# Attention scores of the four-layer transformer on two 64-row halves of TensorE, two key blocks per exponential, and a new order of the later work

**Profile.** One profiled execution on the slowest core, in us unless ns is written; L12 is line 12 of the kernel. 1 busy time (PEld: TensorE's weight loads), 2 busy tenths in 40 slices (PEclk: granted clock), 3 DMA queues, 4 the chain that ended last, 5 costly groups with the idle time before them and its releaser, 6 DMA issues. The chain is left out here.

```text
span 697.9 us, 16045 instructions; the slowest of 8 cores (693.8 to 697.9 us)
## 1 busy us (share of the span) xinstructions
PE 617.4 (88%) x5871; PEld 524.7 (75%) x5871; DVE 520.5 (75%) x1432; ACT 337.8 (48%) x741; POOL 276.6 (40%) x387
## 2 busy tenths in 40 slices
PE   3998798467898898999999999999999999789788
PEld 2897575236776796788899787889987879557668
DVE  5557686877898798888579998885999735784453
ACT  2233546023465655766445577654467534265331
POOL 6612481221585416666103475740157430352000
PEclk9999999799999999999999999999999999999999
DMA  7400000002051000001041000002300012700220
GB/s 199 134 1 1 1 1 1 0 0 99 1 154 60 17 11 15 15 2 32 1 119 66 25 16 15 3 31 69 116 28 28 2 32 91 271 3 2 88 94 6
DMA packets 13286, 32.31 MB, mean 46 GB/s; under 512 B 2917, under 2 KB 6143, under 8 KB 13082
## 3 DMA queue, kind: packets, MB, share of 16 engines
q1 hardware_dynamic: 13210, 31.28, 14.5%
HBM read 31.21 MB, written 0.07 MB: 45 GB/s over the span
## 5 line engine op out<-in xcount | busy, mean ns | idle before, releaser
L1975 ACT ACTIVATE probs_block<-psum 128x512 f32<-128x512 f32 x136 | 78.5, 599 | 62.7 <-PE psum L1606 52.3
L2498 DVE TENSOR_REDUCE negmax<-psum 128x2 f32<-128x1024 f32 (+3 forms) x104 | 87.1, 847 | 15.6 <-PE psum L1579 6.5
L1239 POOL TENSOR_TENSOR q_shift<-ident,negmax 64x256 fp32r<-64x256 f32 x104 | 66.8, 642 | 75.5 <-issue 42.7
L1226 POOL TENSOR_TENSOR rot_sin<-rot_sin,rope 128x256 f32<-128x256 f32 x80 | 63.0, 787 | 66.2 <-DVE rot_sin L2471 64.8
L1631 PEld LDWEIGHTS psum<-v_ones,probs_block 128*64 128x64 f32 x2176 | 67.4, 138 | 10.2 <-issue 6.4
L1631 PE MATMUL psum<-v_ones,probs_block 128*64 128x65 f32 x2176 | 73.6, 224 | 1.2 <-ACT probs_block L1975 0.7
L1227 POOL TENSOR_TENSOR rot_cos<-rot_cos,rot_sin 128x256 f32<-128x256 f32 (+1 forms) x88 | 65.1, 740 | 6.9
L2486 DVE TENSOR_TENSOR q_parts<-rot_cos,q_parts 64x256 fp32r<-64x256 f32 (+1 forms) x112 | 58.6, 523 | 9.1 <-ACT q_parts L1967 7.0
L1599 PE MATMUL psum<-q_parts,k_high 128*128 128x512 f32 x136 | 59.9, 441 | 2.5 <-ACT probs_block L1975 1.5
L1569 PE MATMUL psum<-k_high,q_parts 128*128 128x512 f32 (+3 forms) x208 | 54.2, 343 | 8.4 <-DVE negmax L2498 5.8
L1606 PE MATMUL psum<-q_shift,k_low 128*128 128x512 f32 x136 | 57.4, 422 | 3.2 <-POOL q_shift L1239 3.2
(11 more groups left out here) (385 smaller groups left out, 1564.3 us busy)
## 6 DMA issues: line engine op xcount, KB each, us to landing
stream<-in_expert_w SPq DMA_DIRECT2D x32, 384.0 KB, 3.4
stream<-in_expert_w SPq DMA_DIRECT2D x8, 768.0 KB, 6.5
aw<-in_attn_w SPq DMA_DIRECT2D x16, 224.0 KB, 2.6
wo_sb<-in_wo SPq DMA_DIRECT2D x4, 512.0 KB, 3.9
rope<-in_rope SPq DMA_DIRECT2D x1, 1024.0 KB, 4.9
nv_space<-in_nvw SPq DMA_DIRECT2D x1, 768.0 KB, 9.7
work<-in_l1wq SPq DMA_DIRECT2D x1, 512.0 KB
work<-in_l1wk SPq DMA_DIRECT2D x1, 512.0 KB
```

What stands on the lines that cost most here:

```text
L1226: link(pool.tensor_tensor(to_s, to_s, angle, ALU.mult))
L1239: ins = pool.tensor_tensor(q_shift[HD:P, g, :, cols], ident[mine, mine].unsqueeze(1).broadcast_to([HD, HPG, HD]), negmax[mine, i % 3, :].u ...
L1975: nc.scalar.activation(probs_block[:, b % PBUFS, :], bank[2 + b % SBUFS], ACT.Exp).then_inc(block_exp, 1)
L2498: nc.vector.tensor_reduce(negmax[:, i % 3, 2 * pair:2 * pair + 2], scores, AX.X, ALU.max, negate=True).then_inc(max_done, 1)
```

**Starting point.**

| | before |
|---|---|
| time, median of 3 | 699.07 us |
| profiled execution, span of its slowest core | 697.9 us (cores 693.8 to 697.9) |
| mean granted TensorE clock, by core | 0.980 to 0.985 |
| TensorE (PE) busy | 617.4 us, 88% |
| VectorE (DVE) busy | 520.5 us, 75% |
| ScalarE (ACT) busy | 337.8 us, 48% |
| GpSimd (POOL) busy | 276.6 us, 40% |
| DMA | 32.31 MB, mean 46 GB/s |

**Computes.**

```python
L, H, NH, NKV, HD, FF, E, K = (4, 128, 16, 4, 64, 256, 8, 2)
def _attention(x, wq, wk, wv, wo, cos, sin, causal_bias):
    q = (x @ wq).reshape(b, s, NH, HD).transpose(0, 2, 1, 3)
    k = (x @ wk).reshape(b, s, NKV, HD).transpose(0, 2, 1, 3)
    v = (x @ wv).reshape(b, s, NKV, HD).transpose(0, 2, 1, 3)
    q = q * c + _rot_half(q) * sn
    k = k * c + _rot_half(k) * sn
    k = jnp.repeat(k, rep, axis=1)          # each key head serves 4 query heads
    v = jnp.repeat(v, rep, axis=1)
    scores = jnp.einsum('bhqd,bhkd->bhqk', q, k) / jnp.sqrt(HD) + causal_bias
    attn = jax.nn.softmax(scores, axis=-1)
    out = jnp.einsum('bhqk,bhkd->bhqd', attn, v)
    return out.transpose(0, 2, 1, 3).reshape(b, s, NH * HD) @ wo
for l in range(L):
    x = jnp.clip(x + _attention(_rms(x, ln1_w[l]), ...), -100.0, 100.0)
    x = jnp.clip(x + _moe(_rms(x, ln2_w[l]), ...), -100.0, 100.0)
```

**Patch.** The scores contract 64 rows. The two query heads of a pair stand on partitions 0 to 63 and 64 to 127, and each matmul takes one half of the array's rows and writes to a bank of its own; `rows` and `score_unit` issue the halves in turn. `score_unit` computes up to two key blocks into a pair of banks: three passes (high high, high low, low high) of 256 columns for each block and half, the mask in two passes where there is one, and then rows of ones against `shift_rows`, 512 columns wide for two blocks. One exponential reads both banks. Banks 0, 1 and 2, 3 are taken in turn by `rows` and by the units, where each kind had two banks of its own. High and low parts of the queries are written by one instruction for 128 partitions in place of four and two for 64. Maxima of a sweep of up to 256 keys are taken in one reduction. The steps ahead of the layers keep nearly their old order in `PLACES`; from there on the order is laid out anew (its lists of numbers are left out below).

```diff
-BLOCKS = [(i, kb) for i, (l, g, qt) in enumerate(SWEEPS) for kb in range(qt + 1 if l < LAST else NT)]
-FIRST_BLOCK = [min(b for b, (i, _) in enumerate(BLOCKS) if i == s) for s in range(len(SWEEPS))] + [len(BLOCKS)]
+
+
+def key_blocks(l, qt):
+    return range(qt + 1 if l < LAST else NT)
+
+
+
+UNITS = [(i, tuple(key_blocks(l, qt)[n:n + 2])) for i, (l, g, qt) in enumerate(SWEEPS) for n in range(0, len(key_blocks(l, qt)), 2)]
+FIRST_UNIT = [min(u for u, (i, _) in enumerate(UNITS) if i == s) for s in range(len(SWEEPS))] + [len(UNITS)]
+ROW_HALVES = (slice(0, HD), slice(HD, P))
...
-def pair_in_bank(i):
-
-    return 2 * sweep_keys(i) <= 512
+def row_parts(i):
+
+    return ((0, 1),) if 2 * sweep_keys(i) <= 512 else ((0,), (1,))
...
-        base = FIRST_BLOCK[sweeps[0]]
+        base = FIRST_UNIT[sweeps[0]]
         for i in sweeps:
-            first, last = start + FIRST_BLOCK[i] - base, start + FIRST_BLOCK[i + 1] - 1 - base
-            for pair in range(2):
-                slot = max(first - ROWS_LEAD, ready[SWEEPS[i][1]]) + 0.7 * pair
-                at(slot, "rows", i, pair)
-                at(slot + 0.3, "max", i, pair)
+            first, last = start + 1.7 * (FIRST_UNIT[i] - base), start + 1.7 * (FIRST_UNIT[i + 1] - 1 - base)
+            for part in range(len(row_parts(i))):
+                slot = max(first - ROWS_LEAD, ready[SWEEPS[i][1]]) + 0.7 * part
+                at(slot, "rows", i, part)
+                at(slot + 0.3, "max", i, part)
             at(slot + 0.66, "shift", i)
             at(last + 0.88, "normalise", i)
             at(last + 1.21, "turn", i)
@@ -169,11 +177,11 @@
             if SWEEPS[i][0] == LAST:
                 at(last + 2.9, "own_wo", i)
                 at(last + 1.63, "own_add", i)
-            for b in range(FIRST_BLOCK[i], FIRST_BLOCK[i + 1]):
-                at(start + b - base - LEAD + 0.06, "block", b)
-                at(start + b - base - LEAD + 0.13, "probs", b)
-                at(start + b - base + 0.2 + (0.99 if (FIRST_BLOCK[i + 1] - b) % 2 == 0 else 0), "values", b)
-        return start + FIRST_BLOCK[sweeps[-1] + 1] - base
+            for u in range(FIRST_UNIT[i], FIRST_UNIT[i + 1]):
+                at(start + 1.7 * (u - base) - LEAD + 0.06, "block", u)
+                at(start + 1.7 * (u - base) - LEAD + 0.13, "probs", u)
+                at(start + 1.7 * (u - base) + 0.2, "values", u)
+        return start + 1.7 * (FIRST_UNIT[sweeps[-1] + 1] - base)
...
 PLACES = {
...
+          "rows": "max", "block": "probs"}
+IN_PAIR = ("rows", "block")
...
-SPARE_USERS = [(part, key) for part, key in STEPS if part in READER and part not in IN_WIDE]
 WIDE_USERS = [(part, key) for part, key in STEPS if part in IN_WIDE]
-TURN = {step: n for users in (SPARE_USERS, WIDE_USERS) for n, step in enumerate(users)}
...
+def pair_bank(part, *key):
+    return (0, 2)[TURN[part, key] % 2]
...
-        q_parts = sb("q_parts", [P, NG, HPG, HS], F32R)
+        q_high, q_low = (sb(f"q_{part}", [P, NG, 2, HS], F32R) for part in ("high", "low"))
         k_high, k_low = (sb(f"k_{part}", [P, NG, SEQ], F32R) for part in ("high", "low"))
-
-        q_shift = sb("q_shift", [P, NG, HPG, HS], F32R)
+        own_mask_f = (hmo, sil)
+
+        shift_rows = sb("shift_rows", [P, 3, 2, 2, HD], F32R)
+        probs_block = sb("probs_block", [P, PBUFS, 1024])
         attn_out = sb("attn_out", [P, 2, HPG * HD])
-        probs_block = sb("probs_block", [P, PBUFS, 512])
...
-                    l, g, qt = SWEEPS[i]
-                    pool.wait_ge(max_done, number("max", i, 1))
-
+                    if i >= 3:
+                        pool.wait_ge(block_full, FIRST_UNIT[i - 2])
+                    pool.wait_ge(max_done, number("max", i, len(row_parts(i)) - 1))
 
                     pool.wait_ge(*last_done)
-                    for n in range(2):
-                        mine = slice(HD * n, HD * (n + 1))
-                        cols = slice(query_cols_in_half(l, qt).start + HD * n, query_cols_in_half(l, qt).start + HD * (n + 1))
-                        ins = pool.tensor_tensor(q_shift[HD:P, g, :, cols],
-                                                 ident[mine, mine].unsqueeze(1).broadcast_to([HD, HPG, HD]),
-                                                 negmax[mine, i % 3, :].unsqueeze(2).broadcast_to([HD, HPG, HD]), ALU.mult)
-                        if n == 0:
-                            link(ins)
+
+                    for n, queries in enumerate(ROW_HALVES):
+                        for e, mine in enumerate(ROW_HALVES):
+                            ins = pool.tensor_tensor(shift_rows[mine, i % 3, :, n, :], fold[queries, :].unsqueeze(1).broadcast_to([HD, 2, HD]),
+                                                     negmax[queries, i % 3, e, :].unsqueeze(2).broadcast_to([HD, 2, HD]), ALU.mult)
                     ins.then_inc(shift_ready, 1)
...
                 return bank[wide_bank(part, *key)]
+
+            def take_pair(part, key):
+
+                n, i = TURN[part, key] - 2, sweep_of(part, key)
+                first = pair_bank(part, *key)
+                if n < 0:
+                    pe.wait_ge(ctx_max, number("context_max", 4, NT - 1))
+                    if first > 0:
+                        pe.wait_ge(ctx_exp, number("context_probs", 4, 1, CPAIRS - 1))
+                elif phase(sweep_of(*PAIR_USERS[n])) < phase(i) and experts_before(i, NG * TPH):
+
+                    pe.wait_ge(weighed, number("weigh", *experts_before(i, NG * TPH), NE - 2 if first else NE - 3))
+                else:
+                    wait_read(PAIR_USERS, part, key)
...
-            def rows(i, pair):
+            def rows(i, part):
 
                 l, g, qt = SWEEPS[i]
-                n = sweep_keys(i)
-                pe.wait_ge(high_ready, number("high", l, g, 1 if l == LAST else qt // TPH, KEYS))
-                pe.wait_ge(low_ready, number("low", l, g, OWN_HALF if l == LAST else qt // TPH, (PAIR0, PAIR1)[pair]))
-                if number("rows", i, pair) == 1:
-
-                    pe.wait_ge(ctx_max, number("context_max", 4, NT - 1))
+                n, pairs = sweep_keys(i), row_parts(i)[part]
+                pe.wait_ge(high_ready, last_high(l, g, qt // TPH, pairs))
+                if number("rows", i, part) == 1:
+
                     pe.wait_ge(consts_pool, 4)
                     pe.wait_ge(masks_ready, 1)
-                if pair == 0 and experts_before(i, 1):
-
-                    pe.wait_ge(weighed, number("weigh", *experts_before(i, 1), NE - 3))
-
-                done = number("rows", i, pair) - (2 if pair_in_bank(i) and (pair == 1 or i > 0 and pair_in_bank(i - 1)) else 1)
-                if done > 0:
-                    pe.wait_ge(max_done, done)
-                for e in range(2):
-                    to = bank[pair][:, e * n:(e + 1) * n] if pair_in_bank(i) else bank[e][:, 0:n]
-                    pe.matmul(to, q_parts[:, g, 2 * pair + e, query_cols_in_half(l, qt)], k_high[:, g, 0:n],
-                              start=e == 0 or not pair_in_bank(i), stop=False)
-                if pair_in_bank(i):
-                    both = bank[pair][:, 0:2 * n].rearrange("p (e n) -> p e n", e=2)[:, :, n - P:n]
-                    mm = pe.matmul(both, ident_r[:, :], causal_rows[:, :, :].broadcast_to([P, 2, P]), start=False, stop=True)
-                else:
-                    for e in range(2):
+                to = take_pair("rows", (i, part))
+                for s, p in enumerate(pairs):
+                    for e, mine in enumerate(ROW_HALVES):
+                        pe.matmul(to[e][:, s * n:(s + 1) * n], q_high[mine, g, p, query_cols_in_half(l, qt)], k_high[mine, g, 0:n],
+                                  start=s == 0, stop=False)
+                for k in range(2):
+                    for e, mine in enumerate(ROW_HALVES):
                         if l == LAST:
-                            mm = pe.matmul(bank[e][:, 0:n], ident_bf[:, :], own_rows[:, :], start=False, stop=True)
+                            mm = pe.matmul(to[e][:, 0:n], pick_bf[mine, k, :], own_rows[mine, k, :], start=False, stop=k == 1)
                         else:
-                            mm = pe.matmul(bank[e][:, n - P:n], ident_r[:, :], causal_rows[:, 0, :], start=False, stop=True)
+                            latest = to[e][:, 0:len(pairs) * n].rearrange("p (s n) -> p s n", s=len(pairs))[:, :, n - P:n]
+                            mm = pe.matmul(latest, pick[mine, k, :], causal_rows[mine, k:k + 1, :].broadcast_to([HD, len(pairs), P]),
+                                           start=False, stop=k == 1)
                 mm.then_inc(rows_full, 1)
 
-            def score_block(b):
-
-                i, kb = BLOCKS[b]
+            def score_unit(u):
+
+                i, kbs = UNITS[u]
                 l, g, qt = SWEEPS[i]
-                to = bank[2 + b % SBUFS]
-                q = q_parts[:, g, :, query_cols_in_half(l, qt)]
-                if b >= SBUFS:
```

(175 more changed lines are left out.)

231 lines of the change are left out of this document (109 added, 122 removed), and 169 rows, old and new, of the table PLACES.

**Outcome.** New time over old: 0.9889, so faster.

The changed kernel takes 691.5 us (median of 4 runs, 690.81 to 692.95) against 699.23 us (698.86 to 700.27): ratio 0.9889, 95% interval 0.9875 to 0.9903, 7.7 us faster. In some executions the cores of one die show a lower clock and take longer; the times and ratios here leave these out. The profiled execution spans 691.1 us on its slowest core.

What follows compares the result with a forecast made beforehand. The prediction took TensorE as the limit in the sweeps, busy 47.76 of 50 us. Its terms, -15 + 6 + 8 - 9 = -10 us, gave 689 us, range 668 to 713.

Steps and rivals of the forecast that it cites:

- The maxima: Score passes for the maxima on TensorE: 4n columns per sweep become 2n, 35,000 columns fewer, about 15 us less.
- The score blocks: Score passes and shift of a key block on TensorE: the same 1024 columns if both array halves run together, hardly any change.
- Weight loads: Loads for pairs of halves in blocks and masks on TensorE: up to 25 us if loading sets the pace, taken as 6.
- The way to a slower kernel that was called the strongest: Halves load one after the other, units and maxima queue for two bank pairs, full 25 us: about 712 us; slower 0.28.
- Changes of shape: Turns of the array's shape on TensorE: about 0.1 us each, some 80 more of them, costing 8 us.
- Relief of the other engines: Query parts on VectorE and ScalarE: less work there, so waits behind maxima and projections shrink, giving 9 us.

**Why the prediction was right, and which of its terms were not.**

The prediction was 689 us, 10 us faster: the score passes for the maxima save 15 us, weight loads cost 6, changes of the array's shape 8, and shorter waits behind VectorE and ScalarE give 9. The kernel took 691.5 us, 7.7 us faster (ratio 0.9889, 0.9875 to 0.9903). The direction and the first term were right in mechanism. That the sum came within 3 us of the measurement was luck: three terms were off by 6 to 13 us each, and their errors cancel.

**Main cause.** The layers are bound by TensorE, and two gains there outweigh two losses. The first gain is the columns. The two halves of the array stream two heads at once, so that the score passes for the maxima, which before had used 128 rows for one head's high and low parts, need half of the columns (and leave the low part out). From the first output projection to the last values they fell from 33.8 to 20.4 us. With those passes issued twice, nothing else changed, the kernel took 703.1 us, 11.3 us more: the columns saved are worth more than the whole gain. The second gain is shorter waits of TensorE, about 21 us in that stretch. Against them stand about 21 us for more changes of the array's shape and 4 us for more time at the lower clock.

**The maxima, 15 us predicted.** Right in mechanism and near in size: 13.4 us in that stretch of the trace. With the passes issued twice they took 14.9 us more in the trace, and the kernel 11.3 us more, as the clock was low for less time in that run (3.4 to 6.8 us of the sweeps, by core, against 6.8 to 13.6).

**The score blocks, no change in columns.** Right: three passes of 256 columns on both halves and the shift took 69.5 us, where two passes of 512 on the whole array had taken 70.7. That rests on the halves running together. With the same matmuls issued half by half the kernel took 727.1 us. The Trainium skill, TensorEngine Tiling (Array Packing), Key Properties, says that different tiles can load weights and multiply in parallel; the trace agrees, with 0.12 us for a pair of 256 columns and 0.17 us for four matmuls of 128 columns with their loads.

**Weight loads, 6 us predicted: missed, they cost nothing that can be seen.** The step read the 0.17 us of two 128-row matmuls with 128 columns as a pace of loading that two halves would have to share. Four 64-row matmuls with loads of their own took the same 0.17 us, and a pair of halves with 256 columns took 0.12 us, as one matmul of 256 columns on the whole array does. The way to a slower kernel that was called the strongest, 712 us, hung on this step and fell with it. Its priced terms (25 us of loading in place of 6) would have given 708; the wait for banks, which made up the rest, had no price.

**Changes of shape, 8 us predicted: right in mechanism, mis-sized in price and number.** The step took 0.1 us for each of some 80 more changes. There were 106 more in the stretch, and each costs about 0.2 us. The last pair of 512 columns ahead of a change lasts 0.32 us until the next start, against 0.22 inside a run of one shape, and the first 256 columns behind it last 0.22 against 0.12. Together the changes took 11.2 us before and 32.5 after, 21 us more. The prediction looked only behind the change, at 0.33 us against 0.23 for the first block matmul behind the values. That distance alone doesn't show the price: in the kernel before, a block matmul lasts 0.32 us also behind a projection of the same shape (331.95 to 332.27), and there it is no loss: it and the four matmuls of 128 columns ahead of it take 0.68 us together (331.59 to 332.27), which is the pace of their columns.

```profile
331.59 0.61 PE L1542 MATMUL psum<-aw,xnT 128*128 128x128 f32 x4
331.95 0.48 PE L1599 MATMUL psum<-q_parts,k_high 128*128 128x512 f32 x1
332.27 0.40 PE L1603 MATMUL psum<-causal_block,ident_r 128*128 128x512 f32 x1
```

The Trainium skill, TensorEngine Tiling (Array Packing), Key Properties, says that a change of the tiling mode drains TensorE; the trace agrees, by 0.1 us on either side of a change.

**Relief of the other engines, 9 us predicted: right in direction, too small.** TensorE's reported idle time in the stretch fell by 6.7 us (23.5 to 16.8). With the short waits that lie under the tail of the matmul before, the fall is about 21 us (42.9 to 21.7); how it divides between lighter VectorE and ScalarE and the new order is not shown. How much the chain of the projections matters was misjudged afterwards too: putting ScalarE's casts of the queries back into four pieces, 0.8 us more in each chain on an engine that is busy half of the time, cost 11.2 us (703.6 us), and with VectorE's low parts in pieces as well the cores spanned 706 to 714 us. I had expected under 3 us for both together, as if only TensorE's columns counted, and that fell: the gain needs the columns and the short chains. These two effects don't add up, as each was measured with everything else in place.

**The order.** The prediction gave it no term. The new computation in the old order took 725.4 us, 26 us slower than the kernel before, with TensorE waiting 15 us for exponentials. So the new order is a condition of the gain, not a decoration. Whether it would have helped the old computation was not tried and stays open.

**What was lost unseen.** The change also swapped two waits ahead of the exponential. In the kernel before, the load of the exponential's table (1.28 us, four times in the layers) was done while the scores were computed. After it, the load waited for the scores, TensorE stood 1.1 to 2.2 us for the exponential each time, and behind the longest of these stalls the clock fell from 2.4 to 1.2 GHz, for 7 us on six of the eight cores and for 3 on one. With the two waits back in their old order, and nothing else, the kernel took 686.0 us (ratio 0.9792, 0.9762 to 0.9821), 6.8 us less than the changed kernel. The prediction had no term for this.

**What to carry to other kernels.**

Two small contractions on the two halves of the array's rows cost one if they are issued in turn, here with a bank for each. Count the columns of both halves once, the weight loads as hidden behind 256 columns, and 0.2 us for every change of shape, so group work of one shape: here the changes ate as much as the shorter waits gave. A larger unit with a longer exponential can need a new order of the work around it, and so the two have to be tried together. In a diff, read the order of the waits ahead of an activation that follows one with another table: the wait for its input has to leave the table load free to run ahead, and the idle time in front of the load's own line in the profile tells it at once. Reported idle time leaves out short waits; distances from start to start show them.

**What the runs showed of the hardware that I had not expected.**

- A change of the array's shape costs about 0.2 us, half of it ahead of the first matmul of the new shape and half behind: 0.32 us against 0.22 for the last pair of 512 columns, 0.23 against 0.11 for the first 256 columns. Into the values (64 columns of the array) it is nearer 0.15.
- Weight loads of the two halves overlap: 0.17 us for four loads and four matmuls of 128 columns on 64 rows, as for two on 128 rows.
- With the halves issued one behind the other, the second half's matmuls still start between the last ones of the first (325.34 and 325.35 us), ahead of masks of the first half that stand before them in the program (325.46). This kept the loss at 34 us, where no overlap would have cost some 75 by my estimate from the columns.
- A stall of TensorE of 2.2 us, in a stretch in which it was otherwise busy, was followed by 7 us at the lower clock: the granted clock was 1.00 from 390 to 392 us, 0.54 in the next 2 us and 0.50 until 398. The stall alone doesn't decide it. All eight cores had the same 2.2 us, and six of them fell for 6.8 us, one for 3.4 and one not at all; with the passes for the maxima issued twice all eight stood 2.0 us there, and one fell, for 3.4 us.
- The place of a wait in the program decides whether a table load of 1.28 us comes ahead of it or behind it: idle time ahead of four loads 14.3 us in one order of the two waits, 0.1 us in the other.
